# Attention rebuilt with transposed scores per head pair, and a mixture-of-experts stage fed by gathered rows, on 8 cores

**Trace summary.** How to read it: one execution, slowest core, us unless ns; L and a number is a source line. 1 busy time by engine, 2 the same in 40 slices (tenths; PEclk the granted TensorE clock), 3 DMA queues, 4 the chain that set the end, 5 groups by cost and what they waited for, 6 DMA issues and landing times.

```text
span 3873.8 us, 45589 instructions; the slowest of 8 cores (3753.4 to 3873.8 us)
## 1 busy us (share of the span) xinstructions
PE 2283.0 (59%) x14428; PEld 1188.0 (31%) x14428; DVE 1370.3 (35%) x2338; ACT 1101.5 (28%) x1754; POOL 349.3 (9%) x378
## 2 busy tenths in 40 slices
PE   0234770017777667776666653619888888888600
PEld 0122340004344334343333322204434444444300
DVE  2444330004344434444444445502322222222256
ACT  2101340016446444554434322001122222222200
POOL 0000000000000000000000000350111111111252
PEclk9856885558888879888888765859998998999855
DMA  8544699996547655887960005592567676665598
GB/s 180 163 129 132 71 113 121 126 139 82 69 60 91 82 74 74 98 109 94 114 88 23 12 17 161 102 190 84 201 215 238 205 258 221 239 239 182 170 320 298
DMA packets 133481, 540.57 MB, mean 140 GB/s; under 512 B 28880, under 2 KB 31312, under 8 KB 125520
## 3 DMA queue, kind: packets, MB, share of 16 engines
q0 software_dynamic: 51232, 295.69, 41.1%
q1 hardware_dynamic: 82032, 241.97, 23.5%
HBM read 830.45 MB, written 260.93 MB: 282 GB/s over the span
## 4 chain that ended last, share of the span: by engine, by line
PE 42%; DMA 19%; DVE 11%; issue 10%; another core or an unknown queue 8%; ACT 7%; DVEq 1%; POOL 1%; SPq 1%; ACTq 0%; POOLq 0%
DMA wbytes<-wbf,idxw 11%; PE pbB L463 7%; PE pbS L517 7%; ACT bigE L536 6%; PE pbt L444 6%; PE pbB L920 4%; DMA cb<-ys,posu 3%; PE pbB L926 3%; DVE bigA L451 3%; PE pbS L899 3%; DMA xstage<-xseq 3%; PE pbB L582 2%; DVE pbS L525 2%; PE pbB L351 1%
## 5 line engine op out<-in xcount | busy, mean ns | idle before, releaser
L536 ACT ACTIVATE bigE<-pbS,nmx,one_sb 128x1024 bf16<-128x1024 f32 (+1 forms) x640 | 711.2, 1114 | 498.8 <-PE pbS L517 285.8
L517 PE MATMUL pbS<-latT,qt_sb 128*128 128x512 bf16 x1152 | 402.1, 448 | 226.4 <-ACT bigE L536 226.0
L451 DVE COPY bigA<-pbt 128x1024 bf16<-128x1024 bf16 (+1 forms) x640 | 387.5, 633 | 329.5 <-PE pbt L444 327.2
L444 PE MATMUL pbt<-identb_sb,bigE 128*128 128x128 bf16 x4608 | 383.2, 239 | 117.0 <-DVE bigA L451 97.8
L444 PEld LDWEIGHTS pbt<-identb_sb,bigE 128*128 128x128 bf16 x4608 | 323.9, 108 | 221.3 <-issue 187.7
L920 PE MATMUL pbB<-wbytes,xT 128*128 x1016 | 277.1, 422 | 118.3 <-DMA wbytes<-wbf,idxw 116.9
L463 PE MATMUL pbB<-bigA,latkm 128*128 128x512 bf16 x1152 | 286.4, 405 | 40.8 <-DVE bigA L451 40.3
L1196 DVE TENSOR_TENSOR hmb<-pbB,hss 128x512 bf16<-128x512 f32 x127 | 87.8, 691 | 560.9 <-PE pbB L926 560.9
L970 ACT ACTIVATE ysb<-pbS,wsc 128x1024 f32<-128x1024 f32 x127 | 141.6, 1115 | 468.0 <-PE pbS L899 396.2
L926 PE MATMUL pbB<-wbytes,xT 128*128 x1016 | 256.9, 398 | 0.0
L525 DVE TENSOR_TENSOR pbS<-pbS,bigD 128x512 f32<-128x512 f32 x256 | 170.3, 695 | 241.0 <-PE pbS L517 239.8
(11 more groups left out here) (160 smaller groups left out, 2240.2 us busy)
## 6 DMA issues: line engine op xcount, KB each, us to landing
wbf<-wall POOLq DMA_DIRECT2D x32, 3072.0 KB, 62.8
ys<-ysb SPq DMA_DIRECT2D x127, 512.0 KB, 6.3
xl<-xs SPq DMA_DIRECT2D x127, 272.5 KB
xstage<-xseq SPq DMA_DIRECT2D x64, 512.0 KB, 4.1
xs<-xsfill SPq DMA_DIRECT2D x3, 8720.0 KB, 236.3
xstage<-xown SPq DMA_DIRECT2D x32, 512.0 KB, 4.2
xs<-xsfill SPq DMA_DIRECT2D x1, 8447.5 KB, 155.5
xownst<-xown SPq DMA_DIRECT2D x16, 512.0 KB, 4.8
```

The source lines that it names most:

```text
L444: ins2 = TEN.transpose(pbt[:, half + jj * 128: half + (jj + 1) * 128], Sbuf[:, kc * 128:(kc + 1) * 128], identb[:])
L451: ins2 = VEC.tensor_copy(dst, src)
L517: ins = TEN.matmul(pbS[:, sl:sl + 512], qt_sb[:, h * 128:(h + 1) * 128], latT[:, kj * 512:(kj + 1) * 512], start=True, stop=True)
L536: ins = SCA.activation(out=Sout[:, grp * 1024: grp * 1024 + glen], in_=pbS[:, pp:pp + glen], func=AF.Exp, scale=one_sb[:], bias=nmx8[:, h: ...
```

**Starting point.**

- median of 3 runs: 3878.71 us
- lowest, highest: 3860.11, 3880.12 us
- span of the profiled execution (slowest core, core 7): 3873.8 us
- spans of the 8 cores: 3753.4 to 3873.8 us
- mean granted TensorE clock, core 7: 0.795 of full speed
- busy: TensorE, VectorE, ScalarE, GpSimd: 2283.0, 1370.3, 1101.5, 349.3 us
- DMA, whole span: 540.57 MB, mean 140 GB/s

**Reference program.**

```python
def attn(x):                       # x: layernormed, (4, 4096, 1024)
    kv = (x @ w_kv_down) @ w_kv_up # rank 128, then 2 x 1024
    k, v = split(kv); q = x @ w_q  # 16 heads of 64
    att = softmax(where(causal, q @ k.T * 64 ** -0.5, -inf))
    return (att @ v) @ w_out

def ffn(x):                        # x: layernormed
    shared_out = silu(x @ shared_gate_w.T) * (x @ shared_up_w.T) @ shared_down_w.T
    routing = softmax(x @ router_weight.T)
    top_idx = top_k(routing + e_score_bias, 6)
    w = routing[top_idx] / routing[top_idx].sum()
    y_e = (silu(gate_e(x)) * up_e(x)) @ down_e   # experts of width 512
    return sum(w_e * y_e) + shared_out

x = x + attn(layernorm(x))
x = x + ffn(layernorm(x))
```

**Change tried.**

- x is read once for the first normalisation, the rows that a core owns first, with 8 tiles in flight; the residual reads them once more later. A core's rows are now every second 128-row tile of its sequence.
- Attention goes by head pair (8), and in it by group of 512 queries (4), in steps of up to 512 queries and 128 keys for both heads: 68 steps per head pair, 544 in all. K, V and Q are projected per head pair, in portions placed between the steps of the pair before. Scores are taken transposed (keys on the partitions), so their exponentials are used by the value matmul as they are. The bound on the scores stands in an extra row of K and Q, and the sums come from columns of ones beside V. The sum is inverted as exp(-ln(sum)) on ScalarE. Masking is a multiplication on VectorE after the exponential, in the diagonal steps.
- The output projection comes once, after all attention, and stays in SBUF; the second normalisation is interleaved with it.
- The dispatch and its prefilled buffer are gone. Normalised rows are stored once in bf16; the list of rows for each block is made on the chip by one-hot matmuls, and each block gathers its 128 rows. The routing weight is applied in the final sum instead of in each block.
- The cast weights lie in two arrays, gate/up and down, and are gathered apart; the first is gathered as soon as the gate and up matmuls of an earlier block have ended. 20 casts are started at the beginning of attention, 3 after the last projection, 9 after the output projection.

The diff, cut to its core:

```diff
-        def emit_tp(h_t, exp_cnt):
-            TEN.wait_ge(sS.h, exp_cnt)
...
-                wait_tp(TEN, g)
-                cnt = min(8, nkc - b8 * 8)
-                Sbuf = (Ssb, Ssb2, Ssb3, Ssb4)[h_t % 4]
-                for jj in range(cnt):
-                    kc = b8 * 8 + jj
-                    ins2 = TEN.transpose(pbt[:, half + jj * 128: half + (jj + 1) * 128],
-                                         Sbuf[:, kc * 128:(kc + 1) * 128], identb[:])
-                sP.inc(ins2)
-                dst = STsb[:].rearrange("p (kc r) -> p kc r", kc=32, r=512)[
-                    :, b8 * 8: b8 * 8 + cnt, (h_t % 4) * 128:(h_t % 4 + 1) * 128]
-                src = pbt[:, half: half + cnt * 128].rearrange("p (kc r) -> p kc r", kc=cnt)
-                VEC.wait_ge(sP.h, sP.n)
-                ins2 = VEC.tensor_copy(dst, src)
-                tp_ev[b8] = ("V", sV.inc(ins2))
-                tp_gate[b8 % 2] = tp_ev[b8]
-            tp_done[h_t] = tp_ev[ng8 - 1][1]
...
-        def emit_av(hg, part):
-            nk2 = nkc // 2
-            lo, hi = (0, nk2) if part == 0 else (nk2, nkc)
-            if part == 0:
-                TEN.wait_ge(sV.h, max(tp_done[hg * 4], tp_done[hg * 4 + 1],
-                                      tp_done[hg * 4 + 2], tp_done[hg * 4 + 3], av_gate[0]))
-            for kc in range(lo, hi):
-                ins2 = TEN.matmul(pbB[:, 0:512], latkm[:, kc * 128:(kc + 1) * 128],
-                                  STsb[:, kc * 512:(kc + 1) * 512],
-                                  start=(kc == 0), stop=(kc == nkc - 1))
-            sP.inc(ins2)
-            if part == 1:
-                VEC.wait_ge(sP.h, sP.n)
-                ins2 = VEC.tensor_copy(z_sb[:, hg * 512:(hg + 1) * 512], pbB[:, 0:512])
-                av_gate[0] = sV.inc(ins2)
...
-                        Sout = (Ssb, Ssb2, Ssb3, Ssb4)[h % 4]
-                        ins = SCA.activation(out=Sout[:, grp * 1024: grp * 1024 + glen],
-                                             in_=pbS[:, pp:pp + glen],
-                                             func=AF.Exp, scale=one_sb[:], bias=nmx8[:, h:h + 1],
-                                             accum_out=Lbuf[:, h * 8 + grp: h * 8 + grp + 1])
-                        p2[h][grp] = sS.inc(ins)
-                        exp_last[h] = p2[h][grp]
-                if kj % 2 == 1 and not last and todo:
...
+def _group_steps(g):
+    full = []
+    for j in range(4 * g):
+        full.append(([(j, 0, 512, 0)], []))
+        full.append(([(16 + j, 0, 512, 0)], []))
+    k = 4 * g
+    diag = [([(k, 0, 512, 0)], [(0, 0)]),
+            ([(16 + k, 0, 512, 0)], [(1, 0)]),
+            ([(k + 1, 128, 384, 0), (k + 3, 384, 128, 384)], [(0, 0), (0, 384)]),
+            ([(17 + k, 128, 384, 0), (19 + k, 384, 128, 384)], [(1, 0), (1, 384)]),
+            ([(k + 2, 256, 256, 0), (18 + k, 256, 256, 256)], [(0, 0), (1, 256)])]
+    return full, diag
+
+
+def _iterations():
+    its = []
+    for hp in range(8):
+        for g in range(4):
+            full, diag = _group_steps(g)
+            steps = full + diag
+            for i, (pieces, masks) in enumerate(steps):
+                its.append(dict(hp=hp, g=g, pieces=pieces, masks=masks, first=(i == 0),
+                                last=(i == len(steps) - 1), full=(i < len(full)), grp=hp * 4 + g))
+    return its
+
+
+
+TASKS = ([("K", j, 1) for j in range(8)] + [("V", j, 1) for j in range(8)]
+         + [("Q", 0, 4), ("Q", 1, 4), ("C", 0, 1), ("Q", 2, 4), ("C", 1, 1), ("Q", 3, 4), ("C", 2, 1), ("C", 3, 1)])
+NTASK = len(TASKS)
...
+    CHUNKS = {s: [] for s in range(NIT)}
+    for hp in range(7):
+        slots = [s for s, it in enumerate(ITS) if it["hp"] == hp and it["full"]]
+        units = [((hp + 1) * NTASK + i, c) for i, (_, _, k) in enumerate(TASKS) for c in range(k)]
+        for u, unit in enumerate(units):
+            CHUNKS[slots[u * len(slots) // len(units)]].append(unit)
+    FINISHED = {s: [n for n, c in CHUNKS[s] if c == TASKS[n % NTASK][2] - 1] for s in range(NIT)}
...
+    def sync_program():
+        SYN.dma_start(out=idn[:], in_=d_idb[:, :]).then_inc(k_id, 16)
+        for t in range(32):
+            if t >= 8:
+                SYN.wait_ge(a_xn, t - 7)
+            SYN.dma_start(out=xs8[:, (t % 8) * 1024:(t % 8 + 1) * 1024],
+                          in_=d_x[t * 128:(t + 1) * 128, :]).then_inc(a_x[t % 8], 16)
...
+        def project(n, c):
...
+                if n == 16:
+                    TEN.wait_ge(w_q, 16)
+                if n >= 2:
+                    TEN.wait_ge(pj_v, NV[n - 1])
+                    if _task_evictions(n - 2)[1]:
+                        TEN.wait_ge(pj_a, NA[n - 1])
+            if kind == "K":
+                ins = TEN.matmul(bank, wkvu[:, hp * 128:(hp + 1) * 128], latT[:, j * 512:(j + 1) * 512],
+                                 start=True, stop=True)
+            elif kind == "V":
+                for q in range(4):
+                    kt = 4 * j + q
+                    ins = TEN.matmul(bank[:, q * 128:(q + 1) * 128], latT[:, kt * 128:(kt + 1) * 128],
+                                     wkvu[:, 1024 + hp * 128:1024 + (hp + 1) * 128], start=True, stop=True)
+            elif kind == "Q":
+                for cc in (2 * c, 2 * c + 1):
+                    ins = TEN.matmul(bank, wq[:, cc * 1024 + hp * 128:cc * 1024 + (hp + 1) * 128],
+                                     xnT[:, cc * 2048 + j * 512:cc * 2048 + (j + 1) * 512],
+                                     start=(cc == 0), stop=(cc == 7))
+            else:
+
+                nq = hp * NTASK + (16, 17, 19, 21)[j]
+                TEN.wait_ge(pj_v, NV[nq + 1])
+                TEN.wait_ge(pj_a, NA[nq + 1])
+                if j == 0:
+                    TEN.wait_ge(w_rdy, hp + 1)
+                ins = TEN.matmul(bank, wcol[hp % 2][:], absq[:, (j % 2) * 512:(j % 2 + 1) * 512],
+                                 start=True, stop=True)
+            if c == TASKS[n % NTASK][2] - 1:
+                ins.then_inc(pj_mm, 1)
...
+        def scores(s):
+            it = ITS[s]
+            hp, g = it["hp"], it["g"]
+            if it["first"] and g == 0:
+                TEN.wait_ge(pj_v, NV[(hp + 1) * NTASK])
+                if hp == 0:
+                    TEN.wait_ge(pj_a, NA[NTASK])
+                    TEN.wait_ge(pool_set, 12)
+            if s >= 2:
+                TEN.wait_ge(e_done, s - 1)
+            for h, (kk, qq) in enumerate(((K_A, Q_A), (K_B, Q_B))):
+                o = (s % 2) * 1024 + h * 512
+                for kt, q0, w, c0 in it["pieces"]:
+                    ins = TEN.matmul(pS[:, o + c0:o + c0 + w], kk[hp % 2][:, kt * 128:(kt + 1) * 128],
+                                     qq[hp % 2][:, g * 512 + q0:g * 512 + q0 + w], start=True, stop=True)
+            ins.then_inc(sc_done, 1)
+
+        def values(s):
+            it = ITS[s]
+            hp, grp = it["hp"], it["grp"]
+            if it["masks"]:
+                TEN.wait_ge(m_done, MCOUNT[s + 1])
+            else:
+                TEN.wait_ge(e_done, s + 1)
+            if it["first"] and grp >= 1:
+                TEN.wait_ge(y_free, grp)
+            for h in range(2):
+                for i, (kt, q0, w, c0) in enumerate(it["pieces"]):
+                    ins = TEN.matmul(pY[:, h * 512 + q0:h * 512 + q0 + w],
+                                     V_P[hp % 2][:, kt * 192 + h * 64:kt * 192 + h * 64 + 128],
+                                     pT[:, (s % 4) * 1024 + h * 512 + c0:(s % 4) * 1024 + h * 512 + c0 + w],
+                                     start=it["first"], stop=(it["last"] and i == 1))
+            ins.then_inc(av_done, 1)
+
+        scores(0)
+        scores(1)
+        for s in range(NIT):
+            if s + 2 < NIT:
+                scores(s + 2)
+            for n, c in CHUNKS[s]:
+                project(n, c)
+            values(s)
+
+
...
+        def outproj(t):
+            if t == 0:
+                TEN.wait_ge(yt_done, 32)
+                TEN.wait_ge(e_done, NIT)
+            if t >= 2:
+                TEN.wait_ge(o_add, t - 1)
+            for n in range(2):
+                o = (t % 2) * 1024 + n * 512
+                for hc in range(8):
+                    ins = TEN.matmul(pS[:, o:o + 512], yT[:, hc * 2048 + t * 128:hc * 2048 + (t + 1) * 128],
+                                     wout[:, hc * 1024 + n * 512:hc * 1024 + (n + 1) * 512],
+                                     start=(hc == 0), stop=(hc == 7))
+            ins.then_inc(o_mm, 1)
...
+        def row_list(t):
+
+            TEN.wait_ge(r_oh, t + 1)
+            if t == 0:
+                TEN.wait_ge(ln_xT, 16)
+            for k in range(6):
+                ins = TEN.matmul(pJ[:, 0:256], ohr[:, (t % 2) * 768 + k * 128:(t % 2) * 768 + (k + 1) * 128],
+                                 ohb[:, (t % 2) * 1536 + k * 256:(t % 2) * 1536 + (k + 1) * 256],
+                                 start=(t == 0 and k == 0), stop=(t == 15 and k == 5))
+            ins.then_inc(r_ohmm, 1)
```

(268 more changed lines are left out.)

1219 lines of the change are left out of this document (448 added, 771 removed).

**Effect.** New time over old: 0.833, so faster.

The changed kernel takes 3221.46 us (median of 5 runs, 3213.27 to 3276.17), beside 3860.11 us before (median of 5 runs, 3849.75 to 3880.12): a ratio of 0.833, 95% interval 0.829 to 0.838. It is some 640 us faster, and 811 us slower than forecast; the forecast range ended at 2590 us.

The account below looks back on a forecast made before the run. Attention was taken as bound by nearly full TensorE and ScalarE; stages 165 + 800 + 330 + 865 + 214 = 2374 us, plus 36 us for late casts, gave 2410 us, between 2290 and 2590 us.

Parts of the forecast that it names:

- The forecast for the blocks: Expert block stage: gate and up weights start earlier, cutting 116.9 us of weight waits; 920 us falls to about 865 us.
- stalls of the row gathers: Expert blocks, slower case only: row gathers of 127 blocks stall TensorE by 2 us more each.
- the sentence on the way to a slower kernel: Whole kernel: 544 attention steps without overlap, about 4 us each, plus row-gather stalls, give about 4050 us; no chance given.
- Attention: Attention stage: 544 steps, both engines nearly full, about 800 us with masks, group changes and hand-overs, from 1939 us.
- 615 forecast: TensorE in attention: four 512-column matmuls a step, about 520 us, and some 400 more for projections, 95 us.
- 692 forecast: ScalarE in attention: exponentials 607 us, plus an estimated 85 us for 32 inversions and 28 absolute values.
- a copy of the same shape: ScalarE in attention: one 128x1024 exponential without a sum taken as 1115 ns, from a copy's time; 607 us in all.
- First stage: First normalisation and first projections: 421 us falls to about 165 us with one pass over x.
- Between attention and blocks: Output projection to shared expert: 380 us loses dispatch and reload, gains the output projection; about 330 us before late casts.
- late casts: Before the blocks: the last nine casts queue and may just finish as the shared expert does; 36 us added.
- Weight waits: Expert blocks: 116.9 us of waits for gathered weights shrink because gate and up weights start earlier; stage about 865 us.
- Final sum: Last stage: moves the same rows and keeps its 214 us.

**Why the prediction was right in direction and wrong in size.**

**The main cause.** The kernel got faster because attention took 772 us instead of 1939 and the first stage 140 instead of 421; the expert blocks took 725 us of that back. It came out at 3221 us and not at 2410 because these blocks took 1645 us instead of the forecast 865; the other four stages together missed by 8 us (1553 measured on core 3, 1545 forecast), which is luck: their errors of -25, -28, +62 and -1 us cancel. The cause of the 1645 us is the place of one instruction: the gather of a block's x rows is issued one block ahead, by GpSimd, behind its wait for the down matmuls. With the x rows gathered three blocks ahead, and nothing else changed, the kernel took 2360 us and the block stage 776 us.

**The step that failed.** The forecast for the blocks, 865 us, is the 920 us of the kernel before less half of its waits for weights: it put the new gather of x rows at nothing, and gave no reason. The bytes are indeed about the same (256 KB a block for 272.5 KB), but it did not ask who issues the gather, behind which wait, and how long before the rows are needed. In the kernel before, SyncE loaded the rows into four buffers in turn, in a program whose waits were for work of four and more blocks back, and TensorE waited for them for 5.7 us in all 127 blocks together (core 7, 2700 to 3700 us):

```profile
L881 PE MATMUL pbt<-idn,xl 128*128 128x128 bf16 x1016 | 77.9, 220 | 5.7 <-DMA xl<-xs 5.7
```

In the changed kernel the ring still has four buffers, and the gather itself waits only for transpositions of four blocks back, which looks like depth; but in GpSimd's program the wait ahead of it is the wait for the down matmuls that run right before gate and up of the current block. What had been blocks of lead became the time of one gate and up, 4 us: the rows were asked for at 2408.1 us, and TensorE was ready for them at 2408.8. The forecast did name stalls of the row gathers, of 2 us a block, but only in the sentence on the way to a slower kernel; the trace shows 4.8 us a block (612.4 us over 127). It had no term for the clock either, which fell from 0.93 to 0.76 in this stage.

**What the 869 us between 1645 and 776 us are.** These are the times of the block stage in the changed kernel and with the x rows gathered three blocks ahead. On core 3 TensorE was idle for 1645 - 1018.5 = 626 us of the block stage; with the x rows three ahead, on core 6, for 776 - 752.3 = 24 us: 602 us of waiting. Its busy time fell by 266 us at the same work, from a granted clock of 0.76 to 0.99: that is the second cost. Only the part of it in the chain lengthens the stage: 183 us in the down matmuls (422.6 to 240.0 us) and 42 us in the transpositions (119.8 to 77.8 us), by estimate some 225 us, a quarter of the 869. Gate and up run beside the gather. In one block of the changed kernel, stretch by stretch (busy us of each engine, then the granted clock, the DMA share and GB/s): down matmuls, gate and up, the wait, and transpositions with the next down matmuls:

```profile
core 3: us, PE busy (x) PEld busy (x) DVE busy (x) ACT busy (x) POOL busy (x), PEclk, DMA share, GB/s
2400.50:2404.60 4.10, 4.10 (x16) 1.89 (x16) 0.69 (x1) 0.00 (x0) 0.00 (x0) 0.50 0.00 0
2405.00:2408.90 3.90, 3.83 (x19) 1.57 (x16) 0.43 (x1) 1.60 (x2) 2.77 (x3) 0.95 0.53 149
2408.90:2413.70 4.80, 0.00 (x0) 0.01 (x1) 0.69 (x1) 0.00 (x0) 0.21 (x1) 0.84 0.67 261
2413.70:2418.40 4.70, 4.67 (x21) 2.46 (x22) 0.69 (x1) 0.10 (x1) 0.00 (x0) 0.50 0.01 3
```

After the wait the transpositions and down matmuls run at 0.50, 1.2 GHz; gate and up, right behind them, at 0.95. The Trainium skill describes such a loop in "TensorE: Matmul & The Clock Gate", section "HAM oscillation — how this bites in real kernels": a DMA wait in each turn lets the clock fall, and the next tile starts cold, every single time. The trace agrees for most blocks, though not for each: the transpositions took 311 ns in the median and 216 ns at the least. A part of this cost was measured: with filler matmuls in the wait, which cover 3.66 us of it, the down matmuls fell from 584 to 455 ns and the stage by 112 us on the same core, the kernel by 3%. The wait is the cause, the clock an addition to it that goes when the wait goes.

**It is not the gather as such.** Three indirect DMAs a block occupy GpSimd for some 3.8 us (1.26 us from issue to issue), less than the 5.85 us that TensorE needs. With the three in another order, x first, the kernel took 2976 us: 2.18 us less a block on core 3, 1.26 of it the issue that left the chain.

**Attention: right, and a little better.** The steps were forecast at about 800 us for 544, with both engines nearly full; it took 772 us, 1.42 us a step, with TensorE busy for 624 us (615 forecast) and ScalarE for 608 us (692 forecast). The exponential was taken as 1115 ns from a copy of the same shape; it took 1022 ns, which is 51 us less over 544 steps. That copy was not a plain one: it applied the routing weight as well, and without the weight the same copy takes 1023 ns in the changed kernel. The granted clock in attention went from 0.78 to 0.94, with TensorE busy for 81% of the stage instead of 59%. No run takes the changes in attention apart, so how its 1167 us divide among them is not shown.

**First stage: 25 us too high.** 165 us was forecast for one pass over x, 140 us measured.

**Between attention and blocks: too low by 62 us.** 366 us was forecast with 36 us for late casts, 428 us measured. TensorE sat idle for 165 us of it, 71 us of that before transpositions in the second normalisation and 53.5 us before the first block's x rows. With the x rows in time, moving six of the nine late casts to the start of attention brought the first block 19 to 28 us forward, while a wait in the second normalisation rose from 33 to 54 us; the kernel's time didn't change by more than its uncertainty (ratio 0.604, 0.597 to 0.610, after 0.608). So six casts are worth less than half of the 62 us; what the rest is stays open.

**Weight waits: right in kind, too small in size.** Half of the 116.9 us was expected to go. With the x rows in time the block stage took 776 us, 144 us less than the 920 before, with no wait for weights among the larger ones; besides these waits TensorE's busy time fell, from 792 to 752 us, at a granted clock of 0.99 instead of 0.93. So a forecast that had seen the x rows would still have been 89 us too high here, and 50 us too high in all (2410 for 2360).

**Final sum: right.** 214 us forecast, 213 us measured; it moves the same rows, with the weight now in the same VectorE instruction (1285 ns for 1226 ns, hidden behind the gathers, for which VectorE waits 87 us).

**What to carry to other kernels.**

When a load moves to another engine's program, count its lead again: write down the wait that stands ahead of it in that program, what releases that wait, and how long after that the data are needed; buffers and semaphore counts give room, not lead. If the released work comes after the use of the load, the loop is a closed chain, and its period is the sum of its parts, whatever each engine's busy share says. If TensorE waits in every turn, look at the granted clock beside the idle time: the work around the wait is slower too, and both come back with the wait gone.

**What the hardware showed that was not expected.**

- An indirect DMA of 128 rows of 2 KB landed 5.2 us after its issue in the median (cores 6 and 7 of the changed kernel), and TensorE started on it 3.6 to 10.5 us after its issue (5th and 95th percentile over 121 blocks of core 3, 5.7 us on average). The Trainium skill gives in "DMA: Bandwidth & Descriptors", section "Anatomy of one DMA — SWDGE (gpsimd) path", about 2.0 us plus bytes / 436e3; by that the estimate for 256 KB is 2.6 us. The measurement, in a queue shared with weight gathers, is twice that, and it decides.
- An indirect DMA holds GpSimd for 0.99 us and the next one starts 1.26 us after it, also where all its rows are out of bounds, as for most blocks' weights: all 127 gathers of gate and up weights took 0.986 to 1.061 us, while the stage moved some 199 MB (121 GB/s over 1645 us), two fifths of the 500 MB that stores, rows and weights would be if every block fetched its weights (an estimate from 512, 256 and 3072 KB a block).
- Filler matmuls of 3.66 us in each wait brought the granted clock of the stage from 0.74 to 0.92 on core 6, while the kernel gained only 3%: the clock's average says little about how much of it lies on the path.
